# x with channels first loaded in place of TensorE's transposes of x, and queries stored once per part

**Profile.** One profiled execution on the slowest core, in us unless ns is written; L12 is line 12 of the kernel. 1 busy time (PEld: TensorE's weight loads), 2 busy tenths in 40 slices (PEclk: granted clock), 3 DMA queues, 4 the chain that ended last, 5 costly groups with the idle time before them and its releaser, 6 DMA issues. The chain is left out here.

```text
span 2305.0 us, 45403 instructions
## 1 busy us (share of the span) xinstructions
PE 2226.8 (97%) x14649; PEld 1683.4 (73%) x14713; DVE 1575.8 (68%) x2895; ACT 1250.3 (54%) x2203; POOL 1167.2 (51%) x716
## 2 busy tenths in 40 slices
PE   7799999699999999999999999899999999999999
PEld 1577778477777777777777777578888888888887
DVE  7564655589999999999999999665444434444443
ACT  2344444488888898888988989432121211212121
POOL 5333342699989999899989997110101001010100
PEclk9799999799999999999999999899999999999999
DMA  7499999999999999999999998432111102111110
GB/s 264 173 337 337 349 343 335 367 390 342 351 372 353 346 341 351 376 348 342 338 384 345 346 352 286 123 114 87 51 50 41 59 32 68 64 44 51 37 37 19
DMA packets 242706, 538.39 MB, mean 234 GB/s; under 512 B 29757, under 2 KB 83005, under 8 KB 242634
## 3 DMA queue, kind: packets, MB, share of 16 engines
q1 hardware_dynamic: 231272, 519.83, 62.7%
q10 hardware_dynamic: 11362, 17.67, 2.3%
HBM read 419.94 MB, written 117.47 MB: 233 GB/s over the span
## 5 line engine op out<-in xcount | busy, mean ns | idle before, releaser
L1048 POOL TENSOR_TENSOR b_more_bias<-b_more_bias,b_more_mask 128x1024 f32<-128x1024 f32 x320 | 680.4, 2173 | 53.3 <-DMA b_more_bias<-in_fside_Bx16xSxS 41.5
L1085 PEld LDWEIGHTS b_p_t<-k_ident,b_prob 128*128 128x128 f32 x4096 | 476.0, 141 | 179.6 <-issue 105.3
L1085 PE MATMUL b_p_t<-k_ident,b_prob 128*128 128x128 f32 x4096 | 588.6, 277 | 1.1 <-ACT b_probt L1155 0.9
L1146 ACT ACTIVATE b_prob<-b_more_bias,b_negmax 128x1024 f32<-128x1024 f32 x384 | 441.2, 1149 | 56.8 <-DVE b_negmax L1208 47.9
L1208 DVE CUSTOM_DVE_ANT_0 b_more_bias<-b_p_s,b_more_bias 128x1024 f32<-128x1024 f32 x384 | 464.2, 1209 | 4.6 <-POOL b_more_bias L1048 2.1
L1217 DVE COPY b_probt<-b_p_t 128x512 f32<-128x512 f32 x512 | 352.7, 689 | 64.7 <-PE b_p_t L1085 62.9
L1066 PE MATMUL b_p_s<-m_key,m_q 128*128 128x512 f32 x1024 | 366.5, 439 | 20.7 <-PEq L121 13.2
L1439 POOL TENSOR_TENSOR f_ht_f<-f_y,f_b 128x512 f32<-128x512 f32 x28 | 36.0, 1286 | 622.7 <-DVE f_y L1645 622.7
L1155 ACT ACTIVATE b_probt<-b_p_t 128x512 f32<-128x512 f32 x512 | 297.5, 581 | 6.9 <-PE b_p_t L1085 6.9
L1099 PE MATMUL b_p_pair<-b_probt,b_val 128*32 128x256 f32 x4096 | 274.3, 386 | 1.1 <-DVE b_ctxn L1232 1.1
L1514 PE MATMUL f_p_h<-f_ht_hi,f_w 128*128 128x512 f32 x1008 | 256.8, 397 | 0.6 <-DVE k_third L1696 0.6
(11 more groups left out here) (262 smaller groups left out, 3238.5 us busy)
## 6 DMA issues: line engine op xcount, KB each, us to landing
b_more_bias<-in_fside_Bx16xSxS SPq DMA_DIRECT2D x384, 512.0 KB, 6.3
m_bias<-in_fside_Bx16xSxS SPq DMA_DIRECT2D x128, 512.0 KB, 5.5
m_q<-q_scratch SPq DMA_DIRECT2D x64, 512.0 KB, 6.9
m_key<-k_scratch SPq DMA_DIRECT2D x64, 512.0 KB, 6.1
q_scratch<-a_out_hi SPq DMA_DIRECT2D x64, 256.0 KB, 2.4
q_scratch<-a_out_lo SPq DMA_DIRECT2D x64, 256.0 KB, 2.4
k_scratch<-a_out_hi SPq DMA_DIRECT2D x64, 256.0 KB, 3.8
k_scratch<-a_out_lo SPq DMA_DIRECT2D x64, 256.0 KB, 4.4
```

The source lines that it names most:

```text
L1048: pool.tensor_tensor(bias[buf], bias[buf], mask[r], ALU.add).then_inc(masked, 1)
L1085: last = pe.transpose(bank[:, c * P:(c + 1) * P], prob[:, j % NPROB, kc * P:(kc + 1) * P], keep["ident"][:, :])
L1146: act.activation(prob[:, j % NPROB, :], bias[j % NBIAS], ACT.Exp, bias=negmax[:, h % 2, col:col + 1], scale=-1.0, accum_out=total[:, h % 2 ...
```

**Timings so far.**

| | before |
|---|---|
| time, median of 3 (lowest to highest) | 2305.86 us (2303.4 to 2307.76) |
| profiled execution: its time, its span | 2306.8 us, 2305.0 us |
| busy over the span: PE, DVE, ACT, POOL | 97%, 68%, 54%, 51% |
| 219 to 262 us (`projections`, 43 us): PE, ACT, DVE busy | 42.82, 19.10, 24.36 us |
| same stretch: granted clock, DMA share, rate | 1.00, 0.96, 343 GB/s |
| 64 to 90 us (first block): PE busy, granted clock, DMA share | 13.81 us, 0.63, 0.39 |
| q_scratch stores, in all | 128 of 256 KB, median 2.4 us to landing |
| k_scratch stores, in all | 128 of 256 KB, median 3.8 and 4.4 us to landing |
| loads of x for the blocks | 8 of 1024 KB, median 9.7 us to landing |

**Reference program.**

```python
U_o, V_o = gram_schmidt(U), gram_schmidt(V)          # D x 32 each
basis = U_o @ V_o.T
strength = sigmoid(relu(mean(x) @ gate_w1.T + gate_b1) @ gate_w2.T + gate_b2) * sigmoid(safety)
feats = (x @ basis) @ basis.T[:, :32]
x = x + strength * (feats @ resp_w.T + resp_b + safety_bias)
# second layer
x = _ln(x) * (1.0 + scale) + shift                   # scale, shift from the timestep
q, k, v = (x @ W + b, split into heads, for W in Wq, Wk, Wv)
scores = q @ k.T / sqrt(32) + attention_bias, -inf where src_mask
x = x + (softmax(scores) @ v) @ Wo + bo
return x + gelu2((_ln(x) * g2 + beta2) @ W1 + b1) @ W2 + b2
```

**Modification.** The host lays x out a second time as `in_xt`, in 8 blocks of 128 channels by 4 x 512 values. Each block is loaded straight to `xt` (one load of 1 MB per block), ahead of the load of `x`, which stays because VectorE and GpSimd still use it. The transposes of x on TensorE, the copies of them by ScalarE and, for the first block, VectorE, and the waits on them are gone. `xt` moves to the tensors that are there in `conditioning` already, so that the first block's load is issued there, and `rows` in `conditioning` takes space in `bias` instead of its own. Responses 0 and 1 of a block now wait on `lo_set`, since they share PSUM banks with the transposes of y.

The scratch tensors are laid out with the channel ahead of the part. Each of q's two parts is stored once in place of twice, and the load of q in attention reads each row for two partitions. Keys are stored as often as before, at other addresses.

```diff
@@ -127,7 +127,7 @@
         k = Scope(nc, ctx, "c_")
         uv = k.sb("uv", [P, KC, 2 * R])
         uvt = k.sb("uvt", [2 * R, D])
-        rows = k.sb("rows", [2 * R, R, 2 * R])
+        rows = keep["bias"][0:2 * R, 2:4, :].rearrange("p a (i n) -> p (a i) n", n=2 * R)
         picked = k.sb("picked", [2 * R, R])
         norm = k.sb("norm", [2 * R, R])
         normeps = k.sb("normeps", [2 * R, R])
@@ -226,6 +226,7 @@
             load_w(4)
             load_w(5)
             sp.dma_start(keep["x"][:, :, :], io["x"][0].rearrange("(n t p) d -> n p t d", t=NT, p=P)[0]).then_inc(keep["x_in"], 16)
+            sp.dma_start(keep["xt"][:, :, :], io["xt"][0]).then_inc(keep["xt_in"], 16)
             sp.wait_ge(ada_out, 2)
             sp.wait_ge(done, 1)
             sp.dma_start(scratch["cond"], cond[:, :]).then_inc(stored, 16)
@@ -474,9 +475,8 @@
 
     with ExitStack() as ctx:
         k = Scope(nc, ctx, "a_")
-        x, x_in = keep["x"], keep["x_in"]
+        x, x_in, xt, xt_in = keep["x"], keep["x_in"], keep["xt"], keep["xt_in"]
         wo_raw = k.sb("wo_raw", [P, 2, D])
-        xt = k.sb("xt", [P, KC, TB])
         part = xt[:, 0, :]
         feat = k.sb("feat", [P, TB], F32R)
         y, xo = (keep["bias"][:, n:n + 2, :].rearrange("p a (b d) -> p (a b) d", b=2) for n in (0, 2))
@@ -504,14 +504,14 @@
         cond_in, bias_in, bqk_in = k.sem("cond_in"), k.sem("bias_in"), k.sem("bqk_in")
         mask_in, mask_out = k.sems("mask_in", 2), k.sems("mask_out", 2)
         qk_out, v_out, xo_out = k.sems("qk_out", RING), k.sems("v_out", NT), k.sem("xo_out")
-        xt_ps, xt_set, feat_ps, feat_hi, feat_set, resp_ps = (k.sem(n) for n in ("xt_ps", "xt_set", "feat_ps", "feat_hi", "feat_set", "resp_ps"))
+        feat_ps, feat_hi, feat_set, resp_ps = (k.sem(n) for n in ("feat_ps", "feat_hi", "feat_set", "resp_ps"))
         xs_set, y_set, bn_set, stats_set, eps_set, rstd_set = (k.sem(n) for n in ("xs_set", "y_set", "bn_set", "stats_set", "eps_set", "rstd_set"))
         scaled_set, xm_set, xo_set, xmt_ps, hi_set, lo_set = (
             k.sem(n) for n in ("scaled_set", "xm_set", "xo_set", "xmt_ps", "hi_set", "lo_set"))
         out_ps, qk_act, qk_lo, v_set, bq_set, mask_set = (k.sem(n) for n in ("out_ps", "qk_act", "qk_lo", "v_set", "bq_set", "mask_set"))
         wo_in, wo_hi, wo_lo = k.sem("wo_in"), k.sem("wo_hi"), k.sem("wo_lo")
         part_ps, part_set = k.sem("part_ps"), k.sem("part_set")
-        k.taken.append(x_in)
+        k.taken.extend([x_in, xt_in])
         ctx.callback(k.close)
         block = ctx.enter_context(nc.Block())
 
@@ -523,8 +523,9 @@
         xo_blk = scratch["xo"].rearrange("(n t p) d -> n p t d", t=NT, p=P)
         mask_blk = io["mask_Bx1xSxS_bk0"].rearrange("b o (t p) k -> (b o t) p k", p=P)
 
-        parts = [scratch[n].rearrange("(b g h) s r (f n) -> b g f s r h n", g=KC, h=HG, f=2) for n in ("q", "k")]
-        HIGH_PARTS, LOW_PARTS = ((0, 1), (0, 2)), ((2, 3), (1, 3))
+        parts = [scratch[n].rearrange("(b g h) r s (f n) -> b g f s r h n", g=KC, h=HG, f=2) for n in ("q", "k")]
+        HIGH_PARTS, LOW_PARTS = ((0,), (0, 2)), ((1,), (1, 3))
+        STORED = [16 * (len(high) + len(low)) for high, low in zip(HIGH_PARTS, LOW_PARTS)]
         v_blk = scratch["v"].rearrange("(m g) p t c -> m t p g c", g=KC)
 
         def slots(eng, prologue, slot):
@@ -540,6 +541,8 @@
         @block.sync
         def _(sp):
             def load(n):
+                at_least(sp, feat_ps, n)
+                sp.dma_start(xt[:, :, :], io["xt"][n]).then_inc(xt_in, 16)
                 at_least(sp, y_set, NT * n)
                 sp.dma_start(x[:, :, :], x_blk[n]).then_inc(x_in, 16)
 
@@ -554,9 +557,10 @@
             def first_units():
 
                 sp.wait_ge(out_ps, NOUT * (NBLK - 1))
-                for r, tile, there, of in ((0, "q", "q_in", "q"), (KC, "key", "key_in", "k")):
-                    sp.wait_ge(qk_out[r], 64 * 2)
-                    sp.dma_start(keep[tile][:, 0, :].bitcast(F32), scratch[of][0].rearrange("s r n -> (s r) n")).then_inc(keep[there][0], 16)
+                sp.wait_ge(qk_out[0], STORED[0] * 2)
+                sp.dma_start(keep["q"][:, 0, :].bitcast(F32), query_rows(scratch, 0)).then_inc(keep["q_in"][0], 16)
+                sp.wait_ge(qk_out[KC], STORED[1] * 2)
+                sp.dma_start(keep["key"][:, 0, :].bitcast(F32), key_rows(scratch, 0)).then_inc(keep["key_in"][0], 16)
                 sp.wait_ge(mask_out[0], 16)
                 sp.dma_start(keep["mask"][:, :], scratch["mask"][0]).then_inc(keep["mask_in"][0], 16)
                 sp.wait_ge(xmt_ps, KC * NBLK)
@@ -604,7 +608,7 @@
             slot(NBLK - 2, False)
             slot(NBLK - 1, True)
             for i in range(RING):
-                sp.wait_ge(qk_out[i], 64 * NBLK * NQK // RING)
+                sp.wait_ge(qk_out[i], STORED[i // KC] * NBLK)
             for t in range(NT):
                 sp.wait_ge(v_out[t], 16 * NBLK)
             sp.wait_ge(xo_out, 16 * NBLK)
@@ -621,7 +625,6 @@
             def front(n):
                 pool.wait_ge(cond_in, 16 * n if not isinstance(n, int) or n else 16)
                 pool.wait_ge(x_in, 16 * (n + 1))
-                pool.wait_ge(xt_ps, KC * (n + 1))
                 for t in range(NT):
                     pool.tensor_tensor(x[:, t, :], x[:, t, :], cond[:, 2 * D:3 * D], ALU.add).then_inc(xs_set, 1)
                 for t in range(NT):
@@ -646,16 +649,8 @@
         def _(pe):
             ident = keep["ident"][:, :]
 
-            def transpose_x(n, c):
-                if c == 0:
-                    pe.wait_ge(x_in, 16 * (n + 1))
-                at_least(pe, lo_set, KC * (n - 1) + c + 1)
-                for t in range(NT):
-                    last = pe.transpose(xm_bank[c][:, t * P:(t + 1) * P], x[:, t, c * P:(c + 1) * P], ident)
-                last.then_inc(xt_ps, 1)
-
             def features(n):
-                pe.wait_ge(xt_set, KC * (n + 1))
+                pe.wait_ge(xt_in, 16 * (n + 1))
                 at_least(pe, feat_set, n)
                 for c in range(KC):
                     last = pe.matmul(p_feat[c * R:(c + 1) * R, :], keep["m4"][:, c, :], xt[:, c, :], start=True, stop=True)
@@ -669,13 +664,13 @@
                 pe.wait_ge(feat_set, n + 1)
                 if t >= 2:
                     pe.wait_ge(y_set, NT * n + t - 1)
+                else:
+                    at_least(pe, lo_set, KC * (n - 1) + 3 + t)
                 pe.matmul(p_resp[t % 2][:, :], feat[:, t * P:(t + 1) * P], keep["rw"][:, :], start=True, stop=True).then_inc(resp_ps, 1)
 
             def transpose_xm(n, c):
                 if c == 0:
                     pe.wait_ge(xm_set, NT * (n + 1))
-                if c < 2:
-                    pe.wait_ge(xt_set, KC * n + 3 + c)
                 for t in range(NT):
                     last = pe.transpose(xm_bank[c][:, t * P:(t + 1) * P], y[:, t, c * P:(c + 1) * P], ident)
                 last.then_inc(xmt_ps, 1)
@@ -713,8 +708,6 @@
                 last.then_inc(out_ps, 1)
 
             def front(n):
-                for c in range(KC):
-                    transpose_x(n, c)
                 features(n)
                 fold(n)
                 for t in range(NT):
@@ -731,9 +724,6 @@
                     output(m, par, i)
                     if last:
                         continue
-                    if i == 0:
-                        for c in range(KC):
-                            transpose_x(m + 1, c)
                     if i == 1:
                         features(m + 1)
                     if i == 2:
@@ -762,11 +752,6 @@
             for i in range(2):
                 act.dma_start(mask8[:, i, :], mask_blk[i]).then_inc(mask_in[i], 16)
 
-            def empty_xt(n, c):
-                act.wait_ge(xt_ps, KC * n + c + 1)
-                at_least(act, feat_ps, n)
-                act.activation(xt[:, c, :], xm_bank[c][:, :], ACT.Copy).then_inc(xt_set, 1)
-
             def empty_part(n):
                 act.wait_ge(part_ps, n + 1)
                 act.activation(part, p_feat[:, :], ACT.Copy).then_inc(part_set, 1)
@@ -777,8 +762,6 @@
                 act.activation(xm_hi[par][:, c, :], xm_bank[c][:, :], ACT.Copy).then_inc(hi_set, 1)
 
             def front(n):
-                for c in range(0, KC, 2):
-                    empty_xt(n, c)
                 empty_part(n)
                 for c in range(KC):
                     high(n, 0, c)
@@ -798,13 +781,10 @@
                         act.wait_ge(out_ps, NOUT * m + i + 1)
 
                         at_least(act, qk_lo, NQK * m + i - 1)
-                        at_least(act, qk_out[r], 64 * (NQK // RING * m + i // RING))
+                        at_least(act, qk_out[r], STORED[side] * m)
                         bias = bias_qk[:, side, j:j + 1]
                         act.activation(out_f[i % 2], p_out[i % 3][:, :], ACT.Identity, bias=bias, scale=(scale, 1.0)[side])
```

(36 more changed lines are left out.)

**Effect.** The edit saved 1.0% of the run time.

The kernel after takes 2281.83 us (median of 4, 2280.84 to 2283.41) against 2306.81 us (median of 4, 2303.4 to 2311.67) before: ratio 0.9896, 95% interval 0.9884 to 0.9908, or 25 us faster.

| stretch of the profiled execution | before | after | difference |
|---|---|---|---|
| start to the first work on x in `projections` | 65.00 | 66.19 | +1.2 |
| from there to the first product of block 0 | 23.46 | 21.14 | -2.3 |
| first product of `projections` to the end of its last | 320.87 | 300.69 | -20.2 |
| to the first product of `attention` | 13.22 | 12.03 | -1.2 |
| to the first product of `feed_forward` | 1046.18 | 1043.88 | -2.3 |

A forecast was written before the change was run, and what follows sets the result against it. TensorE was taken to bound the projections, provided the DMA engines, at a share of 0.96, don't become the limit. Terms of 12 + 6 + 3.4 = 21.5 us gave a forecast of 2284 us, range 2276 to 2296 us.

The forecast's parts named there:

- The main cause: Projections: TensorE, busy 42.82 of 43 us, sets the pace, so work that leaves it leaves the time.
- The transposes at 12 us: Projections, middle slots: 1.72 us of transposes behind 0.56 us of wait; seven such slots give 12 us.
- the waits at 6 us: Projections: TensorE's waits for x, 6.1 us, should go, as xt loads first and is needed one output later.
- The DMA share stays where it is: Projections: about 1 MB less of some 13.6 MB per slot, against a 6% shorter slot, keeps the share at 0.96.
- The first block at 3.4 us: First block of projections: features start 4.4 us earlier, GpSimd's additions still at 69.73; VectorE starts at 71.0, gaining 3.4 us.
- Nothing elsewhere: Attention moves the same bytes and does the same products; the feed-forward part is untouched.
- The way to a slower kernel: Projections and attention: new store addresses or double q reads slow transfers 5%, 17 us each, some 2318 us; chance of slower 0.05.

**Why the prediction was right, with two terms of its sum off.**

**The main cause.** TensorE sets the pace of the projections stage (busy 42.82 us of 43 before, from 219 to 262 us), and 16 transposes of x per block, with the wait for x ahead of them, stood in line with its products. Its stretch from first to last product went from 320.87 to 300.69 us, 20.2 of the 25 us. With the same transposes put back, but of a constant and with no reader, the kernel took 2297.44 us against 2281.83 us, and that stretch 313.55 us: 12.9 us are TensorE's own time. Of the other 7.3 us, 6.1 us are waits for x that the profile names, and 1.2 us no wait names.

**The transposes at 12 us and the waits at 6 us.** Both steps were right: 12.9 us, and no wait of TensorE is left from 100 to 385 us. For the waits the prediction gave three reasons: x in its new layout is loaded first, is needed one output later, and the queue has less ahead of it. Neither half of the change gives this alone. With only the query half, which makes the queue lighter, the waits stayed at 6.4 us; with only the x half, which gives the new place, TensorE waited 7.1 us for the new load.

**The DMA share stays where it is.** Right: from 170 to 343 us it was 0.97 at 342 GB/s before and 0.95 at 339 GB/s after. The reason holds too: 338 GB/s over slots of 40.9 us moved 13.8 MB per block before, 337 GB/s over 37.9 us moved 12.8 MB after. This step carries more than the prediction said, as it holds only for both halves together. With x's second layout and q still stored twice, the DMA engines went to a share of 1.02 to 1.04 and 367 to 381 GB/s, TensorE waited 7.1 us for the new load, and the kernel took 2292.54 us. The query half alone was worth nothing (2304.83 us on either side). So 12.3 us are the x half's own. The query half adds 10.7 us by the times of the two kernels, or 12.7 us as the rest of the 25 us; the two differ by the 2 us between the measurements of the kernel before. In the profiled executions 9.0 us of it lie between first and last product of the stage and 2.9 us at the stage's end. It adds them only because the x half needs the room: a slot of 37.9 us that moved what the x half alone moves in its slots of about 40 us at 374 GB/s would need an estimated 374 x 40 / 37.9, some 395 GB/s. Issuing is not what held the x half back: moving 8 issues per block to ScalarE's queue gave 2293.04 us, no gain.

**The first block at 3.4 us.** Mis-sized: from the first work on x to the first product it gained 2.3 us. The step had VectorE start as soon as GpSimd's first addition is done, and kept TensorE's durations. In the kernel after, TensorE was still the last to arrive, at a granted clock of 0.50 (1.2 GHz) from 64 to 85 us. Before, the transposes ran from 65.0 us and the clock stood at 1.00 from 69.0 to 75.8 us, which gave the features and the fold 1.06 and 1.13 us; after, 1.93 and 2.07 us. With the transposes put back the clock rose again, at 69.7 us, and the fold took 1.12 us: 3.6 us of transposes cost the block 1.5 us only.

**Nothing elsewhere.** Not quite: from the last product of the projections on, the profiled execution gained another 4.2 us, and the conditioning stage ended 1.2 us later. The 1.2 us go with the moment at which the clock fell and not with the change: in the seven kernels profiled the first work on x came at 65.0 to 65.1 us in the three whose clock fell at 58.8 to 59.2 us, two of which have the added load as well, and at 65.7 to 66.7 us in the four whose clock fell at 56.0 to 58.2 us. Of the 4.2 us, 1.2 us is a shorter end of the stage, and it goes with q's stores: from the last product to the first of attention it was 13.2 us before, 12.0 to 12.1 us in the three kernels that store each part of q once in one piece, and 14.9 and 15.1 us in the two that store it twice beside the new load. Another 2.3 us lies in attention, where a wait for a load of q is missing after:

```profile
PE b_p_s L1066 <- DMA m_q<-q_scratch: 3.6, 1, 3.6
```

That wait is no effect of q's layout: the kernel with the transposes put back has the new layout and waited 3.7 us, while the x half alone, with the old layout, did not wait and had the shortest attention stage (1043.05 us). Why it comes and goes was not settled. The last 0.7 us lie in the feed-forward part.

**The way to a slower kernel.** New addresses and doubly read rows were to slow the transfers by 5%. The query half alone shows no such cost: q's loads land in a median of 6.6 us against 6.9 us before, and the time is the same.

**The total.** 2284 us was forecast and 2281.83 us measured. The terms came to 21.5 us and the change to 25 us; the surplus lies in the stretch between the products (20.2 us against 12 + 6) and in the 4.2 us behind it, which no term had.

**What to carry to other kernels.**

When work leaves the engine that sets the pace, divide the bytes per step by the new, shorter step. Here 340 GB/s before, with the engines' share at 0.96, left no room for one more load of 1 MB per block; dropping 2 MB of stores made it. Judge parts of a change together as well as alone; a half that is worth 0 us alone was worth 11 to 13 us in company. And a queue that never waits can be held up by full DMA engines: look at the duration of one issue (547 against 996 ns) and at the DMA share before blaming the issuing.

**What the runs showed that I had not expected.**

- With the doubled stores and the new load, the 16 DMA engines moved 360 to 381 GB/s at a share of 1.01 to 1.05, in every stretch of 43 us from 133 to 391 us, whether one queue issued the stores or two. The Trainium skill, in "DMA: Bandwidth & Descriptors", "Specifications", gives about 358 GB/s as HBM's limit for one core, as half of what two cores share. Here only one core ran, and it moved more.
- Transposes in an otherwise nearly idle stretch were followed by the full clock: with them it was granted from 69.0 us for 6.8 us (68.4 and 69.7 us in two other kernels with transposes there). In the four kernels without them it stayed at 0.50 up to 89.6 to 91.8 us. Removing work from an engine slowed what was left there: the fold from 1.13 to 2.07 us.
- A single wait could cost TensorE more than its length. With the x half alone, a wait of 3.4 us for `xt` was followed by 3.4 us at a granted clock of 0.50 in the middle of the stage, where a product took 0.63 us instead of 0.40. With part of the stores on ScalarE's queue the same came with two waits of 2.8 us.
- Cutting 8 stores per block into 16 halves cost 6.5 us at unchanged bytes. With 39 issues per block one SyncE queue had no wait left, and its slots grew from 38.2 to 40.2 us; with 31 it had slack.
